# A gated attention and expert block: the order of V's split, the mask additions, the layer-norm powers, and the y and z steps

**Trace summary.** One profiled execution on the slowest core, in us unless ns is written; L12 is line 12 of the kernel. 1 busy time (PEld: TensorE's weight loads), 2 busy tenths in 40 slices (PEclk: granted clock), 3 DMA queues, 4 the chain that ended last, 5 costly groups with the idle time before them and its releaser, 6 DMA issues.

```text
span 236.5 us, 2523 instructions
## 1 busy us (share of the span) xinstructions
PE 176.8 (75%) x892; PEld 94.9 (40%) x892; DVE 155.5 (66%) x289; ACT 106.0 (45%) x139; POOL 54.5 (23%) x48
## 2 busy tenths in 40 slices
PE   0980000079039999969799993999999998999694
PEld 0450000023036877424346641344484443476241
DVE  2789947879956849879963895689187661004622
ACT  2533936996075860599232029942206700311200
POOL 2180695994540000182000270000001000000000
PEclk9999999999857999999999998699999999999999
DMA  6999990000033338049940004981400498000682
GB/s 228 365 391 387 388 199 0 0 0 1 0 59 72 68 72 163 14 94 161 240 113 17 0 3 89 169 217 58 89 3 0 95 187 253 0 0 1 131 137 89
DMA packets 56524, 26.93 MB, mean 114 GB/s; under 512 B 49339, under 2 KB 49343, under 8 KB 56511
## 3 DMA queue, kind: packets, MB, share of 16 engines
q1 hardware_dynamic: 56504, 26.76, 45.3%
q10 hardware_dynamic: 8, 0.01, 0.0%
HBM read 11.56 MB, written 4.19 MB: 67 GB/s over the span
## 4 chain that ended last, share of the span: by engine, by line
PE 47%; DVE 15%; issue 14%; DMA 8%; ACT 7%; POOL 6%; SPq 1%; POOLq 0%; DVEq 0%; ACTq 0%
PE bank L883 11%; DMA cx<-in_ctx 6%; PE bank L896 5%; PE bank L897 5%; PE bank L898 5%; PE bank L872 5%; PE bank L873 4%; PE bank L874 4%; PE bank L855 3%; DMA zT<-zhl 3%; POOL x L315 3%; PE bank L862 2%; DVE bn L530 2%; DVE x L626 1%; PE bank L851 1%
## 5 line engine op out<-in xcount | busy, mean ns | idle before, releaser
L883 PE MATMUL bank<-VT_hi,yT 128*128 128x512 f16 x128 | 39.8, 379 | 0.0
L307 POOL TENSOR_TENSOR root<-ve,minus_half 128x4 f32<-128x4 f32 (+1 forms) x9 | 8.6, 951 | 110.0 <-DVE ve L537 110.0
L434 ACT ACTIVATE hT<-bank,b,wdown 128x512 f32<-128x512 f32 x16 | 12.5, 779 | 42.4 <-PE bank L874 42.4
L896 PE MATMUL bank<-UT_hi,zT 128*128 128x512 f16 x64 | 25.5, 398 | 7.8 <-DMA zT<-zhl 7.8
L872 PE MATMUL bank<-yT,W_hi 128*128 128x512 f16 (+1 forms) x80 | 27.1, 339 | 2.5 <-DMA yT<-yhl 1.4
L873 PE MATMUL bank<-yT,W_hi 128*128 128x512 f16 (+1 forms) x80 | 27.1, 338 | 0.0
L874 PE MATMUL bank<-yT,W_lo 128*128 128x512 f16 (+1 forms) x80 | 27.1, 338 | 0.0
L897 PE MATMUL bank<-UT_lo,zT 128*128 128x512 f16 x64 | 25.5, 399 | 0.0
L898 PE MATMUL bank<-UT_hi,zT 128*128 128x512 f16 x64 | 25.3, 395 | 0.0
L883 PE MATMUL bank<-VT_lo,yT 128*128 128x512 f16 x64 | 24.2, 379 | 0.0
L530 DVE BATCH_NORM_STATS2 bn<-x 128x6 f32<-128x512 f32 x32 | 20.8, 682 | 4.4 <-DMA x<-in_x 4.2
(11 more groups left out here) (110 smaller groups left out, 322.1 us busy)
## 6 DMA issues: line engine op xcount, KB each, us to landing
x<-in_x SPq DMA_DIRECT2D x8, 512.0 KB, 11.5
cx<-in_ctx SPq DMA_DIRECT2D x4, 1024.0 KB, 10.4
out<-x SPq DMA_DIRECT2D x16, 256.0 KB, 2.5
hT<-in_L_ffn_W SPq DMA_DIRECT2D x1, 1024.0 KB, 12.8
yT<-in_L_ffn_V SPq DMA_DIRECT2D x1, 1024.0 KB, 14.2
zT<-in_L_ffn_U SPq DMA_DIRECT2D x4, 256.0 KB, 10.0
zT<-zhl SPq DMA_TRANSPOSE x16, 3.1
xqT<-xq SPq DMA_TRANSPOSE x6, 3.2
```

The costliest lines, as they stand in the source:

```text
L883: last = mm(v_bank[t][:, :], s[:, c, :], m[:, :, c, :], start=(n == 0), stop=(n == 3 * C - 1))
L896: mm(o_bank[t][:, :], hi[:, e, :], UT_hi[:, :, e, :], start=(e == 0), stop=False)
```

**Starting point.**

| what | value |
|---|---|
| time, median of 3 runs | 239.62 us (236.41 to 239.99) |
| the profiled execution's own time | 238.91 us |
| its span | 236.5 us |
| PE busy | 176.8 us (75%) |
| DVE busy | 155.5 us (66%) |
| ACT busy | 106.0 us (45%) |
| POOL busy | 54.5 us (23%) |
| DVE's share of the chain that ended last | 15% |
| PE's share of that chain | 47% |

**Reference program.**

```python
def reference(x, ctx_2048, mask, g_xattn, g_ffn, U, V, W1, b1, W2, b2):
    # _layernorm over the last axis, eps 1e-5; _fp8_quant_dequant: scale by 448 / max|.|, round to e4m3, scale back
    # xattn
    a = einsum('bmk,bkn->bmn', _fp8_quant_dequant(_layernorm(x)), _fp8_quant_dequant(ctx_2048)) + mask
    x = x + tanh(g_xattn[0]) * a
    # ffn
    y = _layernorm(x)
    h = relu(einsum('bsd,de->bse', y, W1) + b1)
    alpha = softmax(einsum('bse,ek->bsk', h, W2) + b2)
    vx = einsum('krd,bsd->bskr', V, y)
    uvx = einsum('kdr,bskr->bskd', U, vx)
    return x + tanh(g_ffn[0]) * einsum('bsk,bskd->bsd', alpha, uvx)
```

**Modification.** The order of instructions changes on all engines and nothing is computed differently, but for three details: W1's high part is made by ScalarE from the unscaled W1 with the scale applied on the way, the sum over |V| writes its unused output to `VT_lo`, and the layer-norm values of batch 0's second norm lie in PSUM (bank 1).

```diff
--- before.py
+++ after.py
@@ -126,6 +126,8 @@
         logits = bank[7]
         mv_of_x = bank[7][:, 0:2 * B * T].rearrange("p (g n) -> p g n", n=2)
         newt_of_x = bank[7][:, 2 * B * T:3 * B * T]
+        mv_of_x1_0 = bank[1][:, 0:2 * T].rearrange("p (g n) -> p g n", n=2)
+        newt_of_x1_0 = bank[1][:, 2 * T:3 * T]
         spread_row_at = bank[4][:, 0:2 + K]
         b1_at = bank[6][:, P:P + C]
         sum_at = [bank[6][:, 0:P], bank[3][:, 0:P], bank[5][:, 0:P]]
@@ -281,12 +283,14 @@
                     turn_xq_pair(b + 1, 1)
                 if b:
                     sp.wait_ge(o_ready, T * b)
-                for t in range(T):
+                for t in range(T - 1):
                     turn_z(b, t)
                 if ahead:
                     if b:
                         sp.wait_ge(vy_ready, T * b)
                     turn_y_pair(b + 1, 0)
+                turn_z(b, T - 1)
+                if ahead:
                     turn_y_pair(b + 1, 1)
                 store(b)
             sp.wait_ge(out_stored, 16 * B * T)
@@ -333,31 +337,32 @@
             pool.wait_ge(mask_spread, B)
             shift_ctx(0, 0)
             shift_ctx(0, 1)
+            inverse_root(2, 2 * T, 3 * T)
             unshift_ctx(0, 0)
-            inverse_root(2, 2 * T, 3 * T)
+            inverse_root(3, 3 * T, 4 * T)
             unshift_ctx(0, 1)
-            pool.wait_ge(wscale_ready[0], 1)
+            pool.wait_ge(w1_hi_ready, 1)
             nc.gpsimd.tensor_scalar(W1_raw[:, :, :], W1_raw[:, :, :], wup[:, 0:1], 1.0, ALU.mult, ALU.mult)\
               .then_inc(w1_scaled, 1)
-            inverse_root(3, 3 * T, 4 * T)
             pool.wait_ge(w1_scaled, 1)
-            pool.wait_ge(w1_hi_ready, 1)
             for c in range(C):
                 nc.gpsimd.tensor_tensor(W1_lo[:, c, :], W1_raw[:, c, :], W1_hi[:, c, :], ALU.subtract)\
                   .then_inc(w1_lo_ready, 1)
-            add_mask(1, 0, T)
             shift_ctx(1, 0)
             shift_ctx(1, 1)
+            unshift_ctx(1, 0)
+            unshift_ctx(1, 1)
             inverse_root(4, 0, 2)
-            unshift_ctx(1, 0)
+            add_mask(1, 0, 2)
             inverse_root(5, 2, T)
-            unshift_ctx(1, 1)
-
+            add_mask(1, 2, T)
+
+            pool.wait_ge(u_lo_ready, 2)
+            add_mask(2, 0, T)
             inverse_root(6, T, 2 * T)
-            pool.wait_ge(vy_ready, T)
-            add_mask(2, 0, T)
+            pool.wait_ge(xq_ready, T * 3)
+            add_mask(3, 0, T)
             inverse_root(7, 2 * T, 3 * T)
-            add_mask(3, 0, T)
             inverse_root(8, 3 * T, 4 * T)
 
         @block.scalar
@@ -467,8 +472,9 @@
             norm_x(1, 1)
             sum_abs(0, W1_raw[:, :, :], W1_hi)
             norm_x(2, 2)
-            act.wait_ge(w1_scaled, 1)
-            nc.scalar.activation(W1_hi[:, :, :], W1_raw[:, :, :], ACT.Copy).then_inc(w1_hi_ready, 1)
+            act.wait_ge(wscale_ready[0], 1)
+            act.wait_ge(w_summed, 1)
+            nc.scalar.activation(W1_hi[:, :, :], W1_raw[:, :, :], ACT.Copy, scale=wup[:, 0:1]).then_inc(w1_hi_ready, 1)
             norm_x(3, 3)
             scale_half(1, 1, 0)
             scale_half(1, 1, 1)
@@ -477,10 +483,9 @@
             act.wait_ge(qscale_ready[0], 2)
             for t in range(T):
                 scale_x0(t)
-            act.wait_ge(mask_added, 2 * T)
-            sum_abs(1, V_raw, V_hi)
+            act.wait_ge(mask_added, T)
+            sum_abs(1, V_raw, VT_lo[:, :, :, :].rearrange("p e c s -> p e (c s)"))
             scale_half(0, 1, 0)
-            split_weight(V_raw, V_hi, 1, v_hi_ready)
             act.wait_ge(ln_ready, 5)
             whole_y(0, 0)
             whole_y(0, 1)
@@ -489,6 +494,8 @@
             act.wait_ge(ln_ready, 6)
             whole_y(0, 2)
             whole_y(0, 3)
+            act.wait_ge(mask_added, 2 * T)
+            split_weight(V_raw, V_hi, 1, v_hi_ready)
             hi_y0(2)
             hi_y0(3)
             scale_half(0, 1, 1)
@@ -505,10 +512,14 @@
                 if ahead:
                     act.wait_ge(ln_ready, 7 + b)
                 for t in range(T):
-                    if ahead:
+                    if ahead and t < 2:
                         hi_y(b + 1, t)
                         whole_y(b + 1, t)
                     hi_z(b, t)
+                if ahead:
+                    for t in range(2, T):
+                        hi_y(b + 1, t)
+                        whole_y(b + 1, t)
                 if ahead2:
                     for which in (1, 0):
                         for h in range(2):
@@ -716,9 +727,9 @@
             scales(1)
             half_stats(1, 1)
             spread_stats(T, 2 * T, mv_of_x)
+            floor_ctx(0, 0)
             x_max(0)
             norms(1, T, 2 * T, mv_of_x, newt_of_x)
-            floor_ctx(0, 0)
             floor_ctx(0, 1)
             half_stats(2, 0)
             half_stats(2, 1)
@@ -735,6 +746,11 @@
             all_max(0)
             floor_ctx(1, 0)
             scales(0)
+            dve.wait_ge(gates_ready, 1)
+            link(v.scalar_tensor_tensor(undo_a[:, :], aall[:, 0:1], 1.0 / (FP8_MAX * FP8_MAX), aall[:, 1:2],
+                                        ALU.mult, ALU.mult))
+            join()
+            link(v.tensor_tensor(undo_a[:, :], undo_a[:, :], tgates[:, 0:1], ALU.mult))
             floor_ctx(1, 1)
             for t in range(T):
                 shift_x0(t)
@@ -743,25 +759,19 @@
                     unshift_x0(t - 1)
             join()
             unshift_x0(T - 1)
-            dve.wait_ge(gates_ready, 1)
-            link(v.scalar_tensor_tensor(undo_a[:, :], aall[:, 0:1], 1.0 / (FP8_MAX * FP8_MAX), aall[:, 1:2],
-                                        ALU.mult, ALU.mult))
-            join()
-            link(v.tensor_tensor(undo_a[:, :], undo_a[:, :], tgates[:, 0:1], ALU.mult))
-            join()
             add_attn(0, 0)
             attn_stats(0, 0)
             add_attn(0, 1)
             attn_stats(0, 1)
-            spread_stats(0, 2)
+            spread_stats(0, 2, mv_of_x1_0)
             add_attn(0, 2)
             attn_stats(0, 2)
-            norms(4, 0, 2)
+            norms(4, 0, 2, mv_of_x1_0, newt_of_x1_0)
             add_attn(0, 3)
             attn_stats(0, 3)
-            spread_stats(2, T)
+            spread_stats(2, T, mv_of_x1_0)
             weight_scale(1)
-            norms(5, 2, T)
+            norms(5, 2, T, mv_of_x1_0, newt_of_x1_0)
             lo_y0(0)
             lo_y0(1)
             shift_x(1, 0)
@@ -800,14 +810,18 @@
                 weigh(b, 0)
                 weigh(b, 1)
                 lo_z(b, 0)
+                if ahead:
+                    lo_y(b + 1, 0)
                 weigh(b, 2)
                 lo_z(b, 1)
+                if ahead:
+                    lo_y(b + 1, 1)
                 weigh(b, 3)
                 lo_z(b, 2)
                 lo_z(b, 3)
                 if ahead:
-                    for t in range(T):
-                        lo_y(b + 1, t)
+                    lo_y(b + 1, 2)
+                    lo_y(b + 1, 3)
                 add_ffn(b, 0)
                 add_ffn(b, 1)
                 if ahead2:
@@ -949,7 +963,8 @@
             pe.wait_ge(y_lo_ready, T)
             for e in range(C):
                 hidden(0, e, 2, T)
-            spread_sum(2)
+                if e == 1:
+                    spread_sum(2)
 
 
             for b in range(B):
```

**Forecast.** TensorE should bound the kernel but waits where the change acts. Gains of 6.5 us (opening), 5.5 us (batch 1) and 1.5 us (turn) sum to 13.5 us, about 12 kept: 227.5 us, between 223 and 234.

**After the run.** The kernel now needs 7.6% less time.

The changed kernel took 220.25 us in the median of four executions against 239.81 us, a ratio of 0.924 with a 95% interval of 0.908 to 0.940. It is faster by 19.56 us. One of the four took 456.84 us; it is left out of the ratio, the median without it is 220.14 us, and nothing in these runs explains it. The profiled execution took 220.36 us, its span 218.0 us, against 236.5 us.

The account below looks back on a forecast made before the run.

Parts of the forecast that it names:

- the opening: Wait before TensorE turns batch 0's first y tiles: terms giving 7 to 8 us, counted as 6.5 us.
- the split of V: Opening, ScalarE: making y before splitting V was counted as a gain of 2.2 us.
- the earlier norm powers of x: Opening: the two norm powers moved earlier were counted as a gain of 1 to 2 us.
- undo_a: Opening: taking this computation off the path was counted as a gain of 0.8 us.
- the norm steps of the first two tiles: Opening, VectorE in batch 0: a small step no longer slowed beside a GpSimd pass, counted at 1.4 us.
- TensorE's wait of 9.51 us: Opening, before the first y tiles are turned: taken as the upper bound on the opening's gain.
- the moved mask additions must end before V is split: Opening: reason given for counting 6.5 us instead of 7 to 8 us.
- PSUM for batch 0's norm values: Opening, VectorE: small steps beside a GpSimd pass take 0.17 instead of 1.97 us; two counted, 1.4 and 1.8 us.
- Batch 1: Batch 3's mask addition stretches four VectorE steps, delaying y, z and TensorE; moving it into idle time gains 5.5 us.
- The turn from batch 0 to batch 1: Last y transposes and slowed z splits cost TensorE 1 to 2 us there; counted as a gain of 1.5 us.
- The cut from 13.5 to 12 us: Whole kernel: about 12 of the summed 13.5 us kept, as one wait usually uncovers another.
- The forecast's strongest case against itself: Masks delay batch 0 and 1 powers, y's second half awaits V's split, DMA order eats batch 1's gain: 238 us.

**Why the prediction was right in its direction and wrong in its size.**

The forecast was 227.5 us, between 223 and 234 us; the kernel took 220.25 us against 239.81 us. The direction held, and all three stages that were named became shorter. Two of the three gains were put too small, the first by 5 us, and the sum was then cut on top.

**The main cause.** Most of the gain, 11.5 of 19.7 us in the two traces, came from the opening (from the first scaling of the context to the first relu of batch 0), and the largest single part of that from what ScalarE does ahead of y, the normed x, in batch 0: it used to wait for V's scale and make V's high part (the split of V) first, and now makes y first. In the changed kernel, putting the split of V back ahead of y cost 6.97 us (227.22 against 220.25 us); in the kernel before, moving the split behind y and nothing else moved the first relu by 4.1 us and gave a time of 233.99 us against 238.54 us.

**The opening was forecast at 6.5 us and gave 11.5 us.** This is the step that failed, by the size of its terms and not by its mechanism. It counted the split of V at its own 2.2 us. But an instruction that stands in the way costs also what it waits for: the layer-norm numbers of batch 0's first tiles were done at 62.71 us, the split's scale came only at 65.61 us, and y began at 67.75 us. The position cost 5.0 us, 2.9 us of waiting and 2.1 us of work, and the row that the forecast rested on carried 8.31 us of waiting beside the 2.19 us. The second term too small was the prologue: 1 to 2 us were counted for the earlier norm powers of x, and the first scaling of x came 3.6 us earlier (27.07 us after the first context scaling before, 23.51 us after). With GpSimd's order of the prologue and the rounding of W1 put back together, 2.3 us of that came back (the time rose to 222.36 us), and the trace doesn't tell the two apart; the other 1.3 us are ascribed, by the traces alone, to VectorE's floor step standing ahead of the maximum of x, which let GpSimd begin its context passes earlier (2.85 instead of 5.15 us after the first context scaling). The computation of the attention's output factor (undo_a) off the path gave 0.85 us, as forecast (0.8), and the norm steps of the first two tiles 1.4 us, as forecast. The four parts, 5.0, 3.6, 0.85 and 1.4 us, add up to the 10.86 us by which y began earlier after the first context scaling (35.50 instead of 46.36 us).

Two reasons for a smaller sum failed with it. The forecast took TensorE's wait of 9.51 us as a bound; that wait fell by 7.27 us, to 2.24 us, but the 3.6 us of the prologue lie ahead of it and come on top. And it took off about 1 us because the moved mask additions must end before V is split; in the changed kernel the mask ended at 63.21 us and the split began at 63.24 us, behind y, so nothing was lost.

**PSUM for batch 0's norm values was worth more than its steps.** The forecast had 1.4 and 1.8 us for them, 3.2 together, from the small steps alone. In the kernel before nothing waited for the second pair of tiles: its numbers were written at 68.10 us and ScalarE came to these tiles at 71.16 us. Its 1.8 us count only once the split stands behind y. With the values back in SBUF and all else changed, the kernel took 224.50 us, 4.25 us more, and the first relu came 5.0 us later. The steps themselves lost 1.6 and 2.0 us. For the rest the trace offers TensorE's lower granted clock behind its longer waits (0.63 from 57 to 67 us, against 0.83); that it is the cause is not shown.

Small steps with both inputs in SBUF that met a GpSimd pass over 512 or more columns took 0.60 to 1.97 us and ended with a GpSimd instruction; those with one input in PSUM took 0.15 to 0.17 us beside such passes. The Trainium skill, page "SBUF — State Buffer", section "Who interferes with whom", says that a VectorE instruction with two SBUF inputs contends with a GpSimd instruction that reads SBUF, and that their lock is exclusive and the order of issue decides which of the two blocks. These traces agree for such passes. They don't for GpSimd's small power: in the kernel before it ran from 95.56 to 96.57 us (128 by 4 elements, both inputs in SBUF), and VectorE's subtraction of the softmax's maximum, 128 by 32 with both inputs in SBUF, took 0.19 us from 95.84 us on, as long as at 215.98 us with GpSimd idle. The same shows in three of the four batches of every trace. There the measurement decides: the wait was seen beside long passes and not beside this short instruction.

**Batch 1 was forecast at 5.5 us and gave 5.6 us.** The mechanism was right, and it was isolated: with the mask addition of batch 3 alone put back behind GpSimd's power of batch 2, four norm steps took 1.2 us each again, TensorE waited 3.65 us for z, the stage grew from 38.15 to 42.49 us and the kernel took 224.36 us. That the size fitted so well was partly luck, since this stage of the kernel before held a stretch at the lower of TensorE's two clocks, 1.2 and not 2.4 GHz (granted clock 0.50 from 146.3 to 152.2 us, behind 3.66 us of waiting). With the same wait the stage took 43.76 us there, 42.49 us in the changed kernel with this mask put back, and 41.30 us in the kernel before with V's split moved behind y.

**The turn from batch 0 to batch 1 was forecast at 1.5 us and gave 2.5 us.** With the order of the z and y steps as before, and all else changed, 0.8 us of this stage came back and nothing that the kernel's time shows (220.33 against 220.25 us). Of the other 1.7 us, 0.34 us are a wait of TensorE for U's scale that is gone, since the sum over |U| is spread earlier; the rest is ascribed, by the traces alone, to batch 2's mask addition, which had run beside the low parts of z and y. Neither was run by itself.

**The cut from 13.5 to 12 us was wrong.** The three gains were summed to 13.5 us and then cut. It was argued that one wait usually uncovers another. Here everything of batch 0 hangs on the same chain (x's maximum, attention, norm, y, hidden layer), and its gains added up; the gains of the stages, 11.5, 2.5 and 5.6 us, reached the end whole, since the last two stages, 38.1 and 35.9 us, did not move at all.

**The forecast's strongest case against itself**, 238 us, supposed that masks and the split, once moved, would hold up powers and y's second half. No power was held up: before each of batch 0's and batch 1's powers GpSimd idled 0.68 us or more. The high part of y's second half did follow the split (65.33 us), but TensorE had the products of the first half to do meanwhile and idled nowhere in the hidden layer. The new 1.0 us wait for z behind y in the DMA queue did show, but with the order of z and y as before that stage was only 0.4 us shorter (37.77 against 38.15 us) and the next 0.4 us longer.

**What to carry to other kernels.**

Where an engine that works in order idles and then does something that the next consumer doesn't need, count the move at the idle time plus the work, from the moment the useful operands were ready, and not at the work alone. Before putting a GpSimd pass over SBUF beside VectorE, look at what VectorE does there: steps of a few elements with both inputs in SBUF paid the rest of a whole GpSimd instruction each here, so move the pass into VectorE's idle time, or put one operand of the small steps into PSUM. When two users of a buffer follow each other, move them together: V's high part lies where a mask lay. With that mask added late, the split ahead of y cost the kernel 7.0 us, 2.3 us of them in waiting for the mask; moving the split alone, with the mask early, gave the first relu 4.1 us.

**What the runs showed of the hardware.**

The same wait of TensorE, 3.65 or 3.66 us before the same products, was followed by a granted clock of 0.65, 0.82 and 1.00 in the 9.6 us from its start in three kernels, and by 15, 21 and 29 matmuls begun. The stage with this wait was 3.1 us longer than the next one at a clock of 1.00, and 5.6 us longer at 0.65: the same wait cost a little less than itself or 1.9 us more, and a forecast from these traces can only give the range. In the changed kernel, which had no such wait, the corresponding stretch (129.0 to 138.6 us) had 40 matmuls at 1.00.

A step of VectorE on a single column waited just as the others: the first step of the attention's output factor, 128 by 1 elements, took 1.72 us from 45.71 us on in the changed kernel, until the GpSimd pass that ran from 45.28 to 47.41 us was through, where the step behind it took 0.16 us. VectorE had 9 us less busy time in the changed kernel than before with the same number of instructions: busy time of VectorE contains such waits, and they don't show as idle time.
